# Attention and mixture of experts on one core: the shared expert's gate and up as one product, and low parts waited for later

## The edit

- Shared expert: gate and up weights stand side by side in one 128-column weight, so one product gives both (rows 0 to 63 gate, 64 to 127 up). Its hidden values take rows 64 to 127 of a tile whose first 32 rows hold the routing weights; the weight of its down product holds bd in the first 32 rows. The separate product with bd, and the threefold weights and splits for it, go.
- split3 can wait for the low part ahead of its third pass, and apply, score, project_out, gate and down use that; their first wait is for the high part. The first turn of a half waits for each normed block by itself.
- The first order: keys ahead of values, the split of Wkv on ScalarE (high) and GpSimd (low) as an entry of its own, ahead of other work.
- In the last tile VectorE makes the last two low parts, and the output goes out in two halves.
- PE_FIRST, DVE_FIRST, ACT_FIRST, POOL_FIRST, PE_TILE, DVE_TILE and ACT_TILE have new orders.

```diff
-        def split3(pe, to, left, right, first=True, last=True):
+        def split3(pe, to, left, right, first=True, last=True, low=None):
             for n, (a, c) in enumerate(PASSES):
+                if low and c == LO:
+                    pe.wait_ge(*low)
                 mm = pe.matmul(to, left[a], right[c], start=first and n == 0, stop=last and n == 2)
             return mm
...
             def score(n, i, wait=True):
-                pe.wait_ge(q_split, CREDIT + 2 * n + u + 1)
+                pe.wait_ge(q_high, 2 * n + u + 1)
...
+                for c in parts:
+                    kk, to = hl(kT_hl, slice(*c)), bank[:, start + c[0]:start + c[1]]
                     pe.matmul(to, q[HI], kk[HI], start=True, stop=False)
                     pe.matmul(to, q[HI], kk[LO], start=False, stop=False)
+                pe.wait_ge(q_split, CREDIT + 2 * n + u + 1)
+                for c in parts:
+                    kk, to = hl(kT_hl, slice(*c)), bank[:, start + c[0]:start + c[1]]
                     mm = pe.matmul(to, q[LO], kk[HI], start=False, stop=True)
...
             def turn(n, s):
-                pe.wait_ge(normed, BLOCKS * n + 4 * (u + 1))
                 pe.wait_ge(p_split, CREDIT + NSTEP * n + s - 1)
-                for i in range(max(j, 4 * u), 4 * (u + 1)):
+                for i in reversed(range(max(j, 4 * u), 4 * (u + 1))):
+                    if j == 0:
+                        pe.wait_ge(normed, BLOCKS * n + PLACE[i] + 1)
...
             def apply(n, s):
-                pe.wait_ge(p_split, CREDIT + NSTEP * n + s + 1)
+                pe.wait_ge(p_high, NSTEP * n + s + 1)
...
-                       first=(j == 0), last=(j == 4 * u + 3)).then_inc(applied, 1)
+                       first=(j == 0), last=(j == 4 * u + 3), low=(p_split, CREDIT + NSTEP * n + s + 1)).then_inc(applied, 1)
...
             def gate(t, g, p, q, r):
-                split3(pe, gate_ps[r][:], hl(w3_hl, 0, p), right).then_inc(gate_mm, 1)
+                split3(pe, up_ps[r] if p == PAIRS else gate_ps[r][:], hl(w3_hl, 0, p), right,
+                       low=(x2_split, t + 1) if p == 0 else None).then_inc(gate_mm, 1)
...
             def down(t, g, p, q):
                 if p == 0:
                     pe.wait_ge(y2_done, t + 1)
-                    pe.wait_ge(weight_split, t + 1)
-                    pe.matmul(acc_ps[:], bd_hhl[:], weightT[:, q, :], start=True, stop=False)
-                pe.wait_ge(act_split, CREDIT + g + 1)
+                low = (act_split, CREDIT + g + 1)
+                if isinstance(t, int) and t == BATCH * TILES - 1 and p >= PAIRS - 1:
+                    low = (last_split, p - PAIRS + 2)
+                pe.wait_ge(act_high, g + 1)
...
-                            first=False, last=(p == PAIRS)).then_inc(down_mm, 1)
+                            first=(p == 0), last=(p == PAIRS), low=low).then_inc(down_mm, 1)
...
-                            pool.tensor_scalar(wkv_hl[:, HI, :], wkv[:], 1.0, 1.0, ALU.mult, ALU.mult)\
-                                .then_inc(pool_setup, 1)
-                            pool.wait_ge(pool_setup, 2)
-                            pool.tensor_tensor(wkv_hl[:, LO, :], wkv[:], f32(wkv_hl[:, HI, :]), ALU.subtract)\
-                                .then_inc(pool_setup, 1)
...
+                    elif what == "wkv":
+                        pool.wait_ge(wkv_high, 1)
+                        pool.tensor_tensor(wkv_hl[:, LO, :], wkv[:], f32(wkv_hl[:, HI, :]), ALU.subtract)\
+                            .then_inc(wkv_split, 1)
...
+            def split_last(t, u):
+                for p in (PAIRS - 1, PAIRS):
+                    full = hf_last[:, u, :] if p == PAIRS else hf[:, (u + p) % 2, :]
+                    wait_apart(dve, ffn_in, FFN_IN, (act_high, t * UNITS + p + 1))
+                    dve.tensor_tensor(act_hl[:, LO, slot(p), :], full, f32(act_hl[:, HI, slot(p), :]), ALU.subtract)\
+                        .then_inc(last_split, 1)
...
-            def gated_out(t, b):
+            def gated_out(t, b, more):
...
-                act.activation(yT[:, 1, :], acc_ps[:], ACT.Identity, bias=gate_bds[:], scale=cur[:, GATE_F:])\
-                    .then_inc(y2_done, 1)
+                for at in (slice(0, HALF),) if more else (slice(0, 2 * P), slice(2 * P, HALF)):
+                    act.activation(yT[:, 1, at], acc_ps[:, at], ACT.Identity, bias=gate_bds[:], scale=cur[:, GATE_F:])\
+                        .then_inc(y2_done, 1)
```

More of the change, by code:

```diff
@@ L101 @@
[L101 to L104, removed]
-OLD_ROW = {"turn", "apply", "wo", "low", "high", "out", "y"}
[L108 to L114, removed]
@@ L115 @@
-DVE_TILE = [("gate", 0), ("hidden", 4), ("norm", 0), ("weigh", 5), ("norm", 1), ("hidden", 5), ("weigh", 6),
[L116 to L127, removed]
+PE_FIRST = [("x", 0), ("keys", 0), ("x", 1), ("project", 0), ("values", 0), ("keys", 1), ("project", 1), ("score", 3),
+            ("score", 2), ("values", 1), ("score", 1), ("score", 0), ("score", 7)]
@@ new lines @@
+DVE_FIRST = [("stats", 0), ("x", 0), ("mod", 0), ("stats", 1), ("x_low", 0), ("x", 1), ("k_sum", 0), ("query", 0),
+             ("x_low", 1), ("k_low", 0), ("max", 3), ("query", 1), ("max", 2), ("mod", 1), ("k_sum", 1),
+             ("inverse", 3), ("inverse", 2), ("max", 1), ("max", 0), ("k_low", 1), ("v_low", 0), ("v_low", 1),
+             ("inverse", 1), ("inverse", 0), ("max", 7)]
+ACT_FIRST = [("wkv", 0), ("x", 0), ("x_high", 0), ("x", 1), ("k_high", 0), ("x_high", 1), ("v_high", 0), ("exp", 3),
+             ("v_high", 1), ("exp", 2), ("k_high", 1), ("exp", 1), ("wo", 0), ("exp", 0)]
@@ new lines @@
+POOL_FIRST = [("rstd", 0), ("rstd", 1), ("weights", 0), ("wkv", 0), ("query", 0), ("query", 1), ("weights", 1),
+              ("norm", 3), ("norm", 2), ("norm", 1), ("norm", 0), ("wo", 0)]
+OLD_ROW = {"turn", "apply", "wo", "low", "high", "out", "y"}
+PE_TILE = [("gate", 4), ("up", 4), ("gate", 5), ("gate", 6), ("up", 5), ("down", 1), ("down", 2), ("up", 6),
+           ("gate", 7), ("x2", 0), ("down", 3), ("down", 4), ("gate", 8), ("up", 7), ("logits", 0), ("down", 5),
+           ("gate", 9), ("up", 8), ("down", 6), ("gate", 10), ("up", 9), ("up", 10), ("down", 7), ("gate", 11),
+           ("gate", 12), ("up", 11), ("down", 8), ("up", 12), ("gate", 13), ("gate", 14), ("weights", 0), ("down", 9),
+           ("up", 13), ("down", 10), ("gate", 15), ("up", 14), ("down", 11), ("up", 15), ("gate", 16), ("down", 12),
+           ("gate", 0), ("gate", 1), ("up", 0), ("down", 13), ("gate", 2), ("down", 14), ("down", 15), ("up", 1),
+           ("down", 16), ("gate", 3), ("up", 2), ("out", 0), ("up", 3), ("down", 0)]
@@ new lines @@
+DVE_TILE = [("gate", 0), ("hidden", 4), ("norm", 0), ("weigh", 5), ("norm", 1), ("hidden", 5), ("weigh", 6),
+            ("hidden", 6), ("weigh", 7), ("br", 0), ("hidden", 7), ("top", 0), ("weigh", 8), ("hidden", 8),
+            ("weigh", 9), ("weigh", 10), ("hidden", 9), ("choose", 0), ("hidden", 10), ("weigh", 11), ("invert", 0),
+            ("share", 0), ("hidden", 11), ("weigh", 12), ("hidden", 12), ("weigh", 13), ("hidden", 13), ("share", 1),
+            ("weigh", 14), ("hidden", 14), ("weigh", 15), ("stats", 0), ("hidden", 15), ("hidden", 16), ("weigh", 0),
+            ("hidden", 0), ("weigh", 1), ("hidden", 1), ("weigh", 2), ("hidden", 2), ("weigh", 3), ("hidden", 3),
+            ("out", 0), ("weigh", 4)]
@@ new lines @@
+ACT_TILE = [("silu", 4), ("high", 3), ("silu", 5), ("high", 4), ("silu", 6), ("high", 5), ("silu", 7), ("x2", 0),
+            ("x2_high", 0), ("high", 6), ("silu", 8), ("affinity", 0), ("high", 7), ("silu", 9), ("silu", 10),
+            ("high", 8), ("high", 9), ("silu", 11), ("silu", 12), ("high", 10), ("high", 11), ("silu", 13),
+            ("weight", 0), ("high", 12), ("silu", 14), ("high", 13), ("silu", 15), ("high", 14), ("silu", 16),
+            ("silu", 0), ("high", 15), ("silu", 1), ("high", 16), ("high", 0), ("out", 0), ("silu", 2), ("silu", 3),
+            ("high", 1), ("high", 2)]
@@ L228, in bass_adaln_attention_moe @@
         hf = probs[:, 4 * HALF:6 * HALF].rearrange("p (r t) -> p r t", r=2)
-        weight3 = probs[:, 6 * HALF:6 * HALF + BLOCKS * 3 * EXPERTS].rearrange("p (k n) -> p k n", k=BLOCKS)
+        weight = probs[:, 6 * HALF:6 * HALF + BLOCKS * EXPERTS].rearrange("p (k e) -> p k e", k=BLOCKS)
         act_hl = pT_hl
@@ L274, in bass_adaln_attention_moe @@
         c_exp = sem("c_exp")
+        mod_ready = sem("mod_ready")
+        wkv_high = sem("wkv_high")
+        wkv_split = sem("wkv_split")
         wo_high = sem("wo_high")
@@ L346, in bass_adaln_attention_moe @@
         act_split = sem("act_split")
+        last_split = sem("last_split")
         down_mm = sem("down_mm")
@@ L414, in _ @@
                 sp.dma_start(w3[:, m, 0:PAIRS, :], many).then_inc(ffn_in, 16)
-                sp.dma_start(w3[:, m, PAIRS, 0:INNER], one).then_inc(ffn_in, 16)
-            sp.dma_start(w3[0:INNER, 2, PAIRS, :], Wd_s).then_inc(ffn_in, 16)
```

(122 more changed lines are left out.)

50 lines of the change are left out of this document (19 added, 31 removed).

## The computation

```python
h = layernorm(x) * (1 + ca) + sa
q = (h @ Wq + bq) + pe;  k, v = split(h @ Wkv + bkv);  k = k + pe
x = x + ga * (softmax(causal(q @ k.T / sqrt(128))) @ v) @ Wo
h = layernorm(x) * (1 + cb) + sb
w_full = top-8 of sigmoid(h @ Wr + br), divided by their sum, zero elsewhere     # token x expert
shared = (silu(h @ Wg_s + bg_s) * (h @ Wu_s + bu_s)) @ Wd_s + bd_s
down = einsum((silu(h @ Wg + bg) * (h @ Wu + bu)), Wd) + bd                       # for each expert
x = x + gb * (shared + einsum("te,eth->th", w_full, down))
```

## The kernel as it stood

| | |
|---|---|
| median of 3 runs | 1039.48 us (1039.32 to 1039.6) |
| profiled execution, its own time | 1039.83 us |
| its span in the trace | 1038.0 us |
| TensorE busy | 1002.0 us, 97% |
| TensorE weight loads busy | 832.9 us, 80% |
| VectorE busy | 785.0 us, 76% |
| ScalarE busy | 643.5 us, 62% |
| GpSimd busy | 562.6 us, 54% |
| granted TensorE clock | 0.995 |

### One profiled run, no edit

The page is one execution under the profiler, slowest core; times in us unless marked ns, Lnnn a source line. Parts: engine busy times, 40 slices in busy tenths (PEclk is TensorE's granted clock), DMA queues, the critical chain, the costliest instruction groups (busy, mean ns, idle before and its releaser), DMA issues.

```text
span 1038.0 us, 20686 instructions
## 1 busy us (share of the span) xinstructions
PE 1002.0 (97%) x5428; PEld 832.9 (80%) x5428; DVE 785.0 (76%) x2025; ACT 643.5 (62%) x1338; POOL 562.6 (54%) x634
## 2 busy tenths in 40 slices
PE   5999999999999999999999999998999999999998
PEld 4788888888888888888888888876777777777886
DVE  5778778677777777787867777785878778787764
ACT  1676666466666556766746666655766566667664
POOL 3655564455555355555535555532866566566664
PEclk9999999999999999999999999998999999999999
DMA  8100000000000000000000000004383483582580
GB/s 255 43 0 0 0 0 1 1 0 0 0 0 0 0 0 0 0 0 0 0 0 1 1 0 0 0 1 88 78 175 80 96 175 67 107 174 62 115 175 11
DMA packets 30535, 44.30 MB, mean 43 GB/s; under 512 B 3201, under 2 KB 13089, under 8 KB 30113
## 3 DMA queue, kind: packets, MB, share of 16 engines
q1 hardware_dynamic: 30496, 43.86, 18.9%
HBM read 41.23 MB, written 2.62 MB: 42 GB/s over the span
## 4 chain that ended last, share of the span: by engine, by line
PE 74%; DVE 9%; issue 7%; ACT 4%; DMA 3%; POOL 2%; DVEq 0%; SPq 0%; POOLq 0%; ACTq 0%
PE mixed L375 22%; PE turned L1326 10%; PE scores L375 9%; PE turned L375 7%; PE project L375 7%; PE scores L1316 6%; PE scores L1318 6%; PE scores L1317 5%; DMA kT_hl<-w_rows 2%; DVE pT_hl L669 2%; DVE probs L976 1%; DVE probs L989 1%; DVE probs L658 1%; ACT scores L1223 1%; ACT pT_hl L1201 1%
## 5 line engine op out<-in xcount | busy, mean ns | idle before, releaser
L490 POOL TENSOR_SCALAR probs<-probs,rtotal 128x512 f32<-128x512 f32 (+7 forms) x256 | 191.4, 751 | 182.3 <-DVE rtotal L663 180.2
L1087 ACT ACTIVATE pT_hl<-turned 128x512 fp32r<-128x512 f32 (+3 forms) x384 | 186.3, 486 | 157.5 <-PE turned L1326 157.5
L375 PE MATMUL mixed<-pT_hl,v_hl 128*128 128x512 f32 (+3 forms) x1152 | 276.0, 364 | 4.8 <-DVE pT_hl L669 2.1
L589 POOL TENSOR_TENSOR pT_hl<-probs,pT_hl 128x512 fp32r<-128x512 f32 x136 | 176.5, 1301 | 115.5 <-ACT pT_hl L1201 115.1
L669 DVE TENSOR_TENSOR pT_hl<-turned,pT_hl 128x512 fp32r<-128x512 f32 (+3 forms) x384 | 211.3, 554 | 32.4 <-ACT pT_hl L1087 30.1
L375 PEld LDWEIGHTS mixed<-pT_hl,v_hl 128*128 128x128 f32 x1152 | 179.2, 190 | 37.7 <-DVE pT_hl L669 21.6
L1326 PE MATMUL turned<-eye,probs 128*128 128x128 f32 x1152 | 183.6, 273 | 0.5 <-DVE pT_hl L669 0.5
L1079 ACT ACTIVATE probs<-probs,nmax 128x512 f32<-128x512 f32 (+6 forms) x224 | 160.2, 716 | 31.1 <-DVE nmax L658 31.1
L658 DVE CUSTOM_DVE_ANT_0 probs<-scores,mask_row 128x512 f32<-128x512 f32 (+6 forms) x224 | 152.9, 685 | 33.1 <-PE scores L1318 32.2
L1326 PEld LDWEIGHTS turned<-eye,probs 128*128 128x128 f32 x1152 | 142.2, 140 | 35.2 <-DVE pT_hl L669 7.2
L1316 PE MATMUL scores<-kT_hl,qT_hl 128*128 128x512 f32 (+5 forms) x384 | 146.0, 380 | 1.7 <-DVE kT_hl L790 0.9
(11 more groups left out here) (147 smaller groups left out, 1361.8 us busy)
## 6 DMA issues: line engine op xcount, KB each, us to landing
kT_hl<-w_rows SPq DMA_DIRECT2D x16, 512.0 KB, 6.0
qT_hl<-w_rows SPq DMA_DIRECT2D x16, 512.0 KB, 9.9
wo_hl<-w_rows SPq DMA_DIRECT2D x16, 512.0 KB, 13.7
arena<-w_rows SPq DMA_DIRECT2D x16, 512.0 KB, 16.3
out_dram<-x SPq DMA_DIRECT2D x8, 256.0 KB, 6.1
x<-in_L_attn_x_dram SPq DMA_DIRECT2D x3, 512.0 KB, 7.3
w<-in_L_ffn_Wg_dram SPq DMA_DIRECT2D x1, 1024.0 KB, 6.8
w<-in_L_ffn_Wu_dram SPq DMA_DIRECT2D x1, 1024.0 KB, 7.3
```

The lines of the kernel that those rows point to most:

```text
L375: mm = pe.matmul(to, left[a], right[c], start=first and n == 0, stop=last and n == 2)
L490: pool.tensor_scalar(probs[:, at], probs[:, at], rtotal[:, i:i + 1], 1.0, ALU.mult, ALU.mult)\
L589: pool.tensor_tensor(act_hl[:, LO, z, :], hf[:, r, :], f32(act_hl[:, HI, z, :]), ALU.subtract)\
L1087: act.activation(pT_hl[:, HI, s % RING, at], turned[s % 2][:, at], ACT.Copy).then_inc(p_high, 1)
```

## On the chip

Change in run time: +0.36%.

The changed kernel took 1043.53 us (median of 12 runs, 1040.49 to 1045.03) against 1039.45 us for the kernel before (12 runs, 1038.53 to 1041.14): a ratio of 1.0036, 95% interval 1.0028 to 1.0043. It is slower by some 4 us. The profiled execution is one of the quicker ones, 1041.93 us with a span of 1040.1 us, so its trace shows 2.1 us of the difference.

What follows compares the result with a forecast made beforehand. TensorE was taken to bound both stages. Savings of 7.4 + 6.4 + 2 + 2 = 17.8 us, rounded down to 16 for friction from the new order, gave 1023 us from 1039.5, range 1013 to 1033.

Steps and rivals of the forecast that it cites:

- Four passes fewer in a tile: Expert stage: four 512-column TensorE passes dropped in each of eight tiles, 0.23 us each, 7.4 us in all, all on the path.
- Low parts waited for later: Attention: waiting ahead of the third pass lets two passes run meanwhile; up to 12.8 us over 32 heads, half counted, 6.4.
- a stop of 0.40 us a head: Attention: six passes should take 2 x 0.53 us but took 1.46; 0.40 us lost as TensorE waits for VectorE's low part.
- The start: Kernel start: splitting the shared weight earlier on GpSimd and asking for it later, with the order, saves about 2 us.
- The end: Kernel end: GpSimd's 1.30 us low part becomes a shorter VectorE operation twice, output goes in halves; about 2 us saved.
- The rival: Some 780 waits inside products each break weight preloading by 0.03 us, 23 us in all: 1051 us; slower by over 0.2%: 0.08.

## Looking back

### Why the prediction was wrong

**The main cause.** 1023 us was forecast and 1043.53 us measured. The kernel after the change is slower because one VectorE operation that the change made smaller waits for GpSimd. Scaling the routing weights went from 128x96 (one source written three times) to 128x32 plain rows in SBUF. Before, each took 0.30 to 0.32 us whatever GpSimd did; now one takes 0.23 us when GpSimd is idle and up to 1.33 us when it is not, ending 0.03 to 0.04 us after a GpSimd operation. In three tiles four of them took over 3 us where 0.96 us was the rule, TensorE stood for about 3 us each time, and its granted clock then fell to half for 3.4 us, twice in the profiled execution. With the three-copy form put back alone the changed kernel took 1031.98 us instead of 1043.53; with the narrow form alone put into the kernel before, that one rose from 1039.6 to 1042.93 us. The new orders have their share in the price: with the narrow form kept and the old orders of the expert stage put back, the changed kernel took 1038.97 us.

**The step that failed.** The prediction put the 7.4 us of dropped passes on the path "as long as TensorE stays the bound", allowed the new order to "give a little of it back", and had no term for VectorE's scaling operation, which the dropped copies leave in another form. TensorE did not stay the bound in every second tile, the first, third and fifth of the steady ones: with the held operations the five steady tiles take 40.7, 38.4, 42.9, 38.4 and 42.9 us, with the three copies put back 38.1 to 38.8. The row that could have warned was there: a copy of 128x2 elements on VectorE in the kernel before had a median of 918 ns and a minimum of 169 ns, while the 128x96 form never left 302 to 315 ns. The five long ones of those seven copies began while GpSimd was at work and ended 0.02 to 0.03 us after its operation; a plain operation of VectorE on SBUF was being held, and a repeated-source one was not. The Trainium skill, page "VectorE: DVE Perf Modes", section "Mode 2×_2P — use both read ports for one tensor", tells that a one-source SBUF operation, fp32 too, may use both read ports, with a condition on its outermost dimension. No run here shows which of the two forms meets it.

With that cause taken away the kernel took 1031.98 us, still 9 us more than the forecast. Of its profiled execution the part up to the first gate product is 3.6 us shorter than before, the first tile 3.8 us longer, the five steady tiles 6.1 us shorter, the rest 2.2 us shorter. The other terms show why.

**Four passes fewer in a tile, 7.4 us.** Right in kind for the steady tiles. With the cause taken away, five of them take 192.0 us instead of 198.1, 1.2 us a tile, where 4 x 0.23 = 0.92 us was counted. The first tile, which the sum counted like the others, loses: up to the work behind its last down product it takes 49.3 us in the changed kernel, and 49.3 with the three-copy form, instead of 45.4, so neither the form nor its waits are behind that. In the changed kernel TensorE waits in that tile 1.0 us for low parts of weights from VectorE, 1.0 us for those from GpSimd and 1.0 us for hidden values, which it did not before. With the old orders (and the narrow form) the first two waits are gone and the tile takes 47.2 us; but there the granted clock was at half for 3.4 us of it instead of 5.6, so how much is the new order's stays open, and so does the cause of the rest.

**Low parts waited for later, 6.4 us.** Attention became 2.1 us shorter, and putting the wait of the product with the values back to the front cost 3.1 us of it, 2.3 us of the kernel's time: half the size or less. What failed here is the step that took a stop of 0.40 us a head between two products as time that a later wait would win back. Those two products are the last of a loop's turn. Before, the second of them (256 columns, not 384 as the prediction had it) was released at 420.66 and the next turn's first product came at 421.23, 0.57 us later; after, its third pass, the last thing with a wait, started at 418.87 and the next turn's first product at 419.44, again 0.57 us. The passes no longer stall, but the loop's turn, which used to run under two of them, now runs bare: the profile puts 4.3 us of waits in 20 places down to "issue". Summed over attention, the time from the start of a 384-column pass of the product with the values to the next of its passes fell from 42.8 us to 33.1, and that from a 256-column pass to the next scores rose from 5.7 us to 14.9; with the wait put back to the front they were 42.8 and 5.8 us again. So what was won in front of the 256-column product was lost behind it, and the gain came elsewhere: 1.7 us of the 3.1 lie between the passes of 512 columns. That the 0.57 us are the sequencer's branch is read from the trace, and not shown by a run of its own. Weight loads of that product that waited for low parts fell from 21.6 to 1.9 us, and little of that was time.

**The start, 2 us.** Nothing that the traces show. The first turn of probabilities starts 0.6 us sooner (31.6 us instead of 32.2), but 0.5 us of that is the first wait, for a transfer (5.6 us instead of 6.2), and that one took 5.1 us in another execution with the same start as before; from its end it is 26.0 us in both kernels. GpSimd's low part of the shared weight still ends at 13.08 us, just before the first product that needs it (12.91 us before), as it stands behind the mask and the head's weights on GpSimd. A new wait came up: the second half of the keys' low part on VectorE, put behind other work, kept TensorE for 4.2 us, and the granted clock was at half from 27.7 us on for 3.4 us.

**The end, 2 us.** Its size stays open. VectorE's last low parts take 0.69 us each, as against 1.30 us on GpSimd, and from the start of the last down pass to the end of the span it is 4.9 us instead of 5.4. The last two tiles and the end are 3.8 us shorter together, and four passes fewer in each of two tiles would be 1.8 of that, which leaves 1.9; in the execution with the three-copy form they are 2.2 us shorter in all, which leaves 0.3.

**The rival** of the prediction, that some 780 waits inside products break the preloading of weights at 0.03 us each, 23 us in all, didn't come about: three passes take 0.70 us where they took 0.69, and moving the wait inside made attention shorter. The 0.03 us was a supposition that no row gave.

### What to carry to other kernels

Before making a VectorE operation smaller or simpler, look whether its duration in the trace depends on GpSimd: sort the single durations of small plain SBUF operations, and see whether the long ones end with a GpSimd operation. A form that is wider and slower on paper, but never held, can be the better one beside a busy GpSimd. And a wait that is taken off an engine at a loop's end may not pay: here 0.57 us of the loop's turn ran under the passes behind the wait, and came to light when the wait moved to the last of them.

### What the runs showed of the hardware that was not expected

A repeated source (three copies by a zero stride, 128x96 fp32) took 0.30 to 0.32 us in all 32 operations of an execution, most of the 24 in steady tiles beside a running GpSimd operation, while 128x32 plain rows took 0.23 us or up to 1.35 us. Whether it is the zero stride, the count of three, or another trait of the form that keeps it free was not separated. Waits of about 3 us on TensorE were followed by 3.4 us at half of the granted clock in two of three cases in the changed kernel, and again in two of three with the wait in attention put back to the front; the waits of up to 1.4 us in the steady tiles with the old orders were not.
